# A three-layer decoder kernel on one core: larger gather pieces, another order around the expert stage, stores on another queue

### What is the reference?

```python
# 1 attention: gated scan over each sequence (gates = sigmoid, values = tanh)
params = einsum('btc,dc->btd', x, W) + b
h_t = gate_t * h_(t-1) + value_t
x = layernorm(x + h)
# 2 cross attention: wkv recurrence with decay over each sequence, keys x, values ctx
y_t = (e1 * aa + e2 * v_t) / (e1 * bb + e2)
x = layernorm(x + y)
# 3 product-key experts
h = einsum(silu(x @ W_up.T + b_up), W_down) + b_down       # 256 -> 1024 -> 128
q = h @ W_q.T; sim = q . keys                              # 8 heads, 2 halves, 45 keys
top 8 of each half, top 8 of the 64 sums -> indices        # 64 of 2048 experts a token
z = silu((h . down_embed[indices]) * softmax(scores))
out = sum z * up_embed[indices]
x = layernorm(x + out)
```

### What does the change do?

`gather` runs in 2 pieces of 16 tokens (it was 4 of 8), with output passes (`outp_rest`) of the group before in pairs or fours between them. On TensorE `spread(experts, 0)` stands between `down` and `sim`, and each `turn` comes one spread later. The result stores go to ScalarE's queue. The attention of group 2 moves from round 0 to the prologue, behind `slots(0)`, with bank 1 for its gates. Further: in the prologue `wkv1(0)` stands ahead of `attn(1)` on ScalarE, GpSimd's part of the wkv of group 0 goes to VectorE, and the last group is normed and stored one sequence at a time.

```diff
 SyncE
-                if not first_group(experts):
-                    store(experts - 1)
...
-            store(GROUPS - 2)
-            store(GROUPS - 1)
+            for r in range(PAR):
+                store_last(GROUPS - 1, r)
...
 GpSimd
-            wkv3(0)
             wkv3(1)
...
 ScalarE
+            def store(g):
+                act.wait_ge(s_ob, g * PAR + PAR + BASE)
+                act.dma_start(out.rearrange("(g r) t d -> g t r d", r=PAR)[g], ob[:, :, :]).then_inc(s_store, 16)
...
                 for n in range(1, 4):
                     up(mixers, n)
+                if not first_group(experts):
+                    store(experts - 1)
                 down(mixers)
                 spread(experts, 0)
                 spread(experts, 1)
-                if ahead is not None:
+                if attn_in_round(ahead):
                     attn(ahead)
-                turned(experts, 0)
                 for n in range(2, NBANK):
+                    turned(experts, n - 2)
                     spread(experts, n)
-                    turned(experts, n - 1)
...
+            wkv1(0)
             attn(1)
-            wkv1(0)
...
             slots(0)
+            attn(2)
...
             weigh(GROUPS - 1, 0)
+            store(GROUPS - 2)
             weigh(GROUPS - 1, 1)
...
 VectorE
-                if isinstance(g, int) and g < 2:
-                    dve.wait_ge(s_num, g * 2 + 2)
+                if g == 1:
+                    dve.wait_ge(s_num, 2)
...
-            out_stats(GROUPS - 1, 0)
-            out_stats(GROUPS - 1, 1)
-            out_norms(GROUPS - 1)
+            for r in range(PAR):
+                out_stats(GROUPS - 1, r)
+                out_norm_last(GROUPS - 1, r)
...
 TensorE
-            PIECES = 4
+            PIECES = 2
...
                         gather(experts, n, piece)
-                        outp_rest(experts - 1, n * PIECES + piece)
+                        outp_rest(experts - 1, (n * PIECES + piece) * 2, 2)
                 gather(experts, 2, 0)
-                outp_rest(experts - 1, 8)
+                outp_rest(experts - 1, 8, 2)
                 mean(mixers, 1)
...
                 gather(experts, 3, 0)
                 var(mixers, 1)
+                outp_rest(experts - 1, 12, 4)
                 gather(experts, 3, 1)
...
                 down(mixers)
+                spread(experts, 0)
                 sim(mixers, 0)
                 sim(mixers, 1)
-                spread(experts, 0)
                 spread(experts, 1)
-                if ahead is not None:
+                if attn_in_round(ahead):
                     attn(ahead)
-                turn(experts, 0)
                 for n in range(2, NBANK):
                     spread(experts, n)
-                    turn(experts, n - 1)
+                    turn(experts, n - 2)
                 z_step(mixers, 0)
+                turn(experts, NBANK - 2)
+                z_step(mixers, 1)
                 turn(experts, NBANK - 1)
-                z_step(mixers, 1)
```

More of the change, by code:

```diff
@@ L218, in decoder_kernel @@
         s_exp_step = sem("expert_vector_step")
+        s_last_step = sem("last_output_norm_step")
         s_out_step = sem("output_norm_step")
@@ L280, in decoder_kernel, with attn_in_round, gates_bank @@
         primed = (s_keep, s_y, s_slotT, s_abpT, s_zpart[2], s_g, s_a, s_ast, s_out, s_ob)
+        def attn_in_round(ahead):
+            return ahead is not None and ahead > 2
+        def gates_bank(g):
+            return ps_out[1] if g == 2 else ps_ln
         def first_group(g):
@@ L345, in turn_rows, with store_last @@
                                        ).then_inc(s_ohrT[n], 16)
[L347 to L350, removed]
+            def store_last(g, r):
+                sp.wait_ge(s_ob, g * PAR + r + 1 + BASE)
+                sp.dma_start(out[g * PAR + r, :, :], ob[:, r, :]).then_inc(s_store, 16)
             def one_round(experts, mixers, ahead):
@@ L379, in _ @@
             turn_rows(GROUPS - 1, 3)
-            store(GROUPS - 2)
-            store(GROUPS - 1)
-            sp.wait_ge(s_store, 16 * GROUPS + DMA_BASE)
+            for r in range(PAR):
+                store_last(GROUPS - 1, r)
+            sp.wait_ge(s_store, 16 * (GROUPS - 1 + PAR) + DMA_BASE)
         @block.gpsimd
@@ L413, in wkv3 @@
                 pool.wait_ge(s_ea, g + 1)
[L414 to L417, removed]
+                pool.wait_ge(s_ctx, g * 16)
                 nc.gpsimd.tensor_tensor(num, ea[:, W:2 * W], vT[:, :, :].rearrange("p k t -> p (k t)"), ALU.mult)
@@ L420, in wkv3 @@
                 nc.gpsimd.tensor_tensor(uk, ea[:, 0:W], aa[:, 0:W], ALU.mult).then_inc(s_num, 1)
-                pool.wait_ge(s_num, g * 2 + 1)
+                pool.wait_ge(s_num, 1)
                 nc.gpsimd.tensor_tensor(num, num, uk, ALU.add).then_inc(s_num, 1)
-            wkv3(0)
             wkv3(1)
@@ L441, in attn @@
             def attn(g):
-                gate_ps = ps_ln[:, :].rearrange("p (s t) -> p s t", t=T)
+                gate_ps = gates_bank(g)[:, :].rearrange("p (s t) -> p s t", t=T)
                 act.wait_ge(s_params, g * 2 + 1)
@@ L452, in attn @@
                     act.wait_ge(s_y, 1 + BASE)
+                if g == 2:
+                    act.wait_ge(s_y, 4 + BASE)
                 for k in range(KC):
@@ L468, in var, with out_stats_last @@
                 nc.scalar.activation(rstd[:, :], ps_ln[:, GT:2 * GT], ACT.Sqrt, bias=eps[:, 0:1]).then_inc(s_rstd, 1)
+            def out_stats_last(g, r):
+                act.wait_ge(s_vo, g * PAR + r + 1)
+                nc.scalar.activation(vo[:, r:r + 1], mv[:, r, 1:2], ACT.Sqrt, bias=eps[:, 0:1]).then_inc(s_ro, 1)
+            def store(g):
+                act.wait_ge(s_ob, g * PAR + PAR + BASE)
+                act.dma_start(out.rearrange("(g r) t d -> g t r d", r=PAR)[g], ob[:, :, :]).then_inc(s_store, 16)
             def silu_table():
@@ L596, in one_round @@
                         indices(mixers, 1)
+                turned(experts, NBANK - 2)
+                z_step(mixers, 0)
                 turned(experts, NBANK - 1)
-                z_step(mixers, 0)
                 z_step(mixers, 1)
@@ L604, in one_round @@
                     var(ahead, 0)
+                choose2(mixers)
                 z_step(mixers, 3)
-                choose2(mixers)
                 z_step(mixers, 4)
@@ L651, in _ @@
             weigh(GROUPS - 1, 0)
+            store(GROUPS - 2)
             weigh(GROUPS - 1, 1)
             spread(GROUPS - 1, 0)
-            for n in range(1, NBANK):
+            spread(GROUPS - 1, 1)
+            for n in range(2, NBANK):
+                turned(GROUPS - 1, n - 2)
                 spread(GROUPS - 1, n)
-                turned(GROUPS - 1, n - 1)
+            turned(GROUPS - 1, NBANK - 2)
             turned(GROUPS - 1, NBANK - 1)
-            out_stats(GROUPS - 1)
+            for r in range(PAR):
+                out_stats_last(GROUPS - 1, r)
         @block.vector
@@ L667, in carry_wait, with stepper @@
                 carriers[0] += 1
-            def stepper(step_sem, per_group, groups_before=0):
+            def stepper(step_sem, per_group, without=None):
                 count = [0]
@@ L676, in step @@
                     ins.then_inc(step_sem, 1)
-                    dve.wait_ge(step_sem, (g - groups_before) * per_group + count[0])
+                    turn = g - 1 if without is not None and g > without else g
+                    dve.wait_ge(step_sem, turn * per_group + count[0])
                     if before_plain:
@@ L689, in _ @@
             wkv_step, wkv_restart = stepper(s_wkv_step, 6)
-            num_step, num_restart = stepper(s_num_step, 2, 2)
+            num_step, num_restart = stepper(s_num_step, 2, 1)
             exp_step, exp_restart = stepper(s_exp_step, 8)
             out_step, out_restart = stepper(s_out_step, 3)
+            last_step, _ = stepper(s_last_step, 2)
             def flat2(t):
@@ L928, in out_norm, with out_norm_last @@
                                         ALU.subtract, ALU.mult).then_inc(s_ob, 1)
+            def out_norm_last(g, r):
+                dve.wait_ge(s_ro, g + r + 1)
+                last_step(0, nc.vector.reciprocal(vo[:, r:r + 1], vo[:, r:r + 1]))
+                dve.wait_ge(s_store, g * 16 + DMA_BASE)
+                nc.vector.tensor_scalar(ob[:, r, :], ps_out[r][:, 0:D], mv[:, r, 0:1], vo[:, r:r + 1],
+                                        ALU.subtract, ALU.mult).then_inc(s_ob, 1)
             def restart():
@@ L1041, in _ @@
             wcols(GROUPS - 1, 3)
-            out_stats(GROUPS - 1, 0)
-            out_stats(GROUPS - 1, 1)
-            out_norms(GROUPS - 1)
-            restart()
+            for r in range(PAR):
+                out_stats(GROUPS - 1, r)
+                out_norm_last(GROUPS - 1, r)
         @block.tensor
@@ L1062, in attn @@
                     for k in range(KC):
-                        last = mm((ps_ln, ps_out[0])[d // KC][:, (d % KC) * GT:(d % KC + 1) * GT],
```

(29 more changed lines are left out.)

### What does the profiler show before the change?

One profiled execution on the slowest core, in us unless ns is written; L12 is line 12 of the kernel. 1 busy time (PEld: TensorE's weight loads), 2 busy tenths in 40 slices (PEclk: granted clock), 3 DMA queues, 4 the chain that ended last, 5 costly groups with the idle time before them and its releaser, 6 DMA issues.

```text
span 426.0 us, 12817 instructions
## 1 busy us (share of the span) xinstructions
PE 344.2 (81%) x5592; PEld 288.3 (68%) x5592; DVE 288.7 (68%) x955; ACT 173.1 (41%) x328; POOL 18.8 (4%) x26
## 2 busy tenths in 40 slices
PE   4340696494899989999999899999996999971995
PEld 3230384354878767978887678788865888961795
DVE  2369645995857499899686998996869825381101
ACT  2351155392022278860152789500545771101610
POOL 7005001003000000000000000000000000000000
PEclk9775579596557999999999999999998999965999
DMA  8900100009498300369174004590830088438000
GB/s 263 342 29 0 49 2 1 2 3 385 81 158 122 79 2 27 135 266 194 35 119 106 3 2 168 240 192 3 149 76 3 2 355 157 90 71 155 3 2 25
DMA packets 76935, 43.61 MB, mean 102 GB/s; under 512 B 68944, under 2 KB 74064, under 8 KB 74576
## 3 DMA queue, kind: packets, MB, share of 16 engines
q1 hardware_dynamic: 76304, 42.79, 39.5%
q10 hardware_dynamic: 576, 0.01, 0.1%
HBM read 24.83 MB, written 1.18 MB: 61 GB/s over the span
## 4 chain that ended last, share of the span: by engine, by line
PE 67%; DVE 10%; ACT 10%; DMA 5%; issue 5%; SPq 3%; DVEq 0%; ACTq 0%
PE bank L1050 45%; PE bank L1232 8%; PE bank L1166 8%; PE bank L1213 4%; ACT Z L529 3%; SPq L344 2%; DMA xT<-xT_in 2%; PE bank L1140 2%; DVE sidx L794 1%; DMA oh_row<-a_scratch 1%; ACT AT L559 1%; ACT scr L518 1%; DMA wa<-attn_WT 1%; PE bank L1228 1%; DVE sval L789 1%
## 5 line engine op out<-in xcount | busy, mean ns | idle before, releaser
L1050 PEld LDWEIGHTS bank<-Z,oh_row 128*64 128x64 bf16 x3072 | 69.5, 130 | 20.8 <-issue 20.8
L1050 PE MATMUL bank<-Z,oh_row 128*64 128x16 bf16 x3072 | 75.1, 207 | 9.5 <-DVE oh_row L874 5.5
L529 ACT CAST Z<-bank 128x512 bf16<-128x512 f32 x96 | 50.1, 604 | 7.2 <-PE bank L1050 6.3
L1050 PE MATMUL bank<-hT,deT 128*128 128x256 f32 x128 | 36.9, 415 | 8.7 <-DVE sidx L794 8.7
L1050 PEld LDWEIGHTS bank<-hT,deT 128*128 128x128 f32 x128 | 31.8, 306 | 13.0 <-issue 11.0
L909 DVE TENSOR_TENSOR wcol<-oh_col,w 64x1536 bf16<-64x1536 bf16 x32 | 30.4, 949 | 12.8 <-PE bank L1050 12.3
L1232 PE MATMUL bank<-ue,A 128*128 128x256 f32 x160 | 38.2, 389 | 0.0
L1232 PEld LDWEIGHTS bank<-ue,A 128*128 128x128 f32 x160 | 36.7, 307 | 0.7
L1166 PE MATMUL bank<-ue,A 128*128 128x256 f32 x96 | 34.9, 462 | 0.0
L1213 PE MATMUL bank<-ident,AT 128*128 128x128 f32 x128 | 22.2, 299 | 14.1 <-ACT AT L559 9.2
L1050 PE MATMUL bank<-aa,wup 128*128 128x256 f32 x128 | 32.2, 411 | 0.5 <-DVE aa L708 0.5
(11 more groups left out here) (154 smaller groups left out, 535.3 us busy)
## 6 DMA issues: line engine op xcount, KB each, us to landing
oh_row<-a_scratch SPq DMA_DIRECT2D x16, 1024.0 KB, 7.6
ue<-up_embed SPq DMA_DIRECT2D x1, 2048.0 KB, 11.5
xT<-xT_in SPq DMA_DIRECT2D x4, 256.0 KB, 3.2
vT<-ctxT_in SPq DMA_DIRECT2D x4, 256.0 KB, 3.6
wup<-W_upT SPq DMA_DIRECT2D x1, 1024.0 KB, 7.7
deT<-down_embed_T SPq DMA_DIRECT2D x1, 1024.0 KB, 7.5
out<-AT SPq DMA_DIRECT2D x4, 256.0 KB, 2.4
wa<-attn_WT SPq DMA_DIRECT2D x1, 512.0 KB, 4.2
```

What stands on the lines that cost most here:

```text
L529: nc.scalar.copy(Z3[:, part, 2 * n:2 * n + 2, :].rearrange("p b t -> p (b t)"), ps_ring[n % 4][:, :]).then_inc(s_zpart[part], 1)
L1050: return nc.tensor.matmul(out_, lhsT, rhs, start=start, stop=stop)
```

### How fast was the old version?

| what | before |
|---|---|
| median of 3 runs | 429.79 us (429.6 to 431.17) |
| profiled execution, its time | 428.0 us |
| profiled execution, its span | 426.0 us |
| PE matmul busy | 344.2 us (81%) |
| DVE busy | 288.7 us (68%) |
| ACT busy | 173.1 us (41%) |
| POOL busy | 18.8 us (4%) |
| mean granted clock of TensorE | 0.88 |
| chain that ended last | PE 67%, DVE 10%, ACT 10%, DMA 5%, issue 5%, SP queue 3% |

### What was expected?

TensorE was taken to set the pace in the rounds, with two places outside that. Savings of 4 + 8 + 5 + 2 + 3 = 22 us, less 0.5 us a round, took 429.8 to about 409 us, range 401 to 418 us.

### What happened to the run time?

The kernel now needs 1.3% less time.

| | before | changed |
|---|---|---|
| median, runs of the same chip session | 430.48 us (4 runs) | 424.75 us (422.84 to 426.29, 4 runs) |
| ratio to before, 95% interval | | 0.9866 (0.9818 to 0.9914) |
| span of the profiled execution | 426.0 us | 420.9 us |

The kernel became 5.7 us faster, not 21, and the time lies outside the range of 401 to 418 us.

What follows compares the result with a forecast made beforehand.

Steps and rivals of the forecast that it cites:

- The store: Last group: issued from ScalarE's queue ahead of two transposing DMAs, the store ends most of TensorE's 9.18 us idle time; 8 us.
- The prologue: Before the first gather: ScalarE's exponentials go ahead of the second attention, VectorE's extra operations about even; 4 us less.
- the step that round 0 is then 2 us shorter: Round 0: its 3.72 us of third-attention matmuls move to the prologue; with a sooner wait for weighted columns, 2 us saved.
- less waiting between spreads and turns: Three rounds: less waiting between spreads and turns, counted with the one-by-one last norm, saves 3 us.
- the term of 5 us: Rounds 1 and 2, a little in last group: paired output passes save 0.29 us each, some eight pairs a round; 5 us.
- The similarities behind a spread: Each round: the similarities, which start VectorE's top-k, stand behind a spread; a cost of 0.5 us a round.
- the step by which the terms add: Whole kernel: the stretches follow one another in the chain, so the savings sum to 22 us.

### Why was the prediction wrong?

The main cause: outside the rounds the kernel gained about 11 us, near the forecast, but the rounds, where four changes were forecast to give about 8 us, became 6 us longer. These four are a gather in large pieces (16 tokens, output passes in pairs), each transposing turn one spread later, the similarities behind a spread, and the third attention moved to the prologue. From the first gather to the last group's gather the profiled execution took 249.3 us before the change and 255.3 us after it. With the four undone and the rest of the change kept it took 250.3 us, and the kernel 414.7 us, 10.1 us less than the changed kernel's 424.75 us. The two profiled executions differ by 8.5 us: 5.0 us in this stretch, 2.0 us in the prologue and 1.4 us at the end, where these edits do little. So 5 of the 10 us are shown to come from the four changes.

- **The store: right.** The prediction counted 8 us for a result store issued ahead of two transposing DMAs and not behind them. The store's move alone took the kernel before from 429.8 to 421.7 us, and the last group's stretch from its first gather to its first output pass from 54.8 to 46.7 us.

- **The prologue: right, a little small.** It counted 4 us for ScalarE's exponentials ahead of the second attention, with three operations more and no slowdown on VectorE about even. The first gather came 3.2 us earlier in the changed kernel, and 4.2 to 5.2 us earlier in four of five further kernels that kept the exponentials ahead. Some of that is chance: four kernels with the very same prologue reached the first gather after 96.8 to 98.7 us.

- **The third attention: it did go into TensorE's idle time ahead of the first gather, but the step that round 0 is then 2 us shorter failed.** Round 0 from `up` to the output pass became 3.0 us longer (40.7 to 43.7 us). The seventh of a round's eight spreads needs VectorE's weighted columns of the last quarter, and those come behind two top-k passes over the similarities. In the kernel before, that spread starts 29.38 us after the first `up` matmul, 1.5 us after its columns are done, so at most 1.5 us of the 3.72 us of matmuls were to be had. In the changed kernel it starts 28.99 us after `up`, just behind its columns, and with the attention back in round 0 alone it starts after 28.94 us: there the matmuls are free. Moved away, they left waits of 1.86 and 3.54 us, and the granted clock fell from 1.00 to 0.50 near the end of the second. With the attention back the clock stayed at 1.00, and the stretch took 41.7 us. The prediction had named the sooner wait for the weighted columns and still booked a gain.

- **The later turns: the step "less waiting between spreads and turns" (3 us with the one-by-one last norm) failed.** The wait that counts lies ahead of the seventh spread and is VectorE's (3.71 us in round 2 of the kernel before, 2.41 us in the changed one). A turn put off by one spread moves from that idle time to behind it. In round 2 the seventh spread starts 26.8 us after `up` with either order; from there to the output pass it took 11.0 us with late turns and 9.9 us with early ones. With the turns back alone, the kernel took 417.0 us; 3.9 us of the 7.7 us gained lie in the stretches with spreads and turns, the rest where this edit does little. The last norm, by itself, gave 0.9 us: from the last output pass to the end 19.4 to 19.5 us in five kernels that have it, 20.4 us in the two that don't; in the profiled run of the changed kernel a low clock (0.67 in the first 5 us of it) hid that.

- **The output passes in pairs: the size per pair was right, the term of 5 us was not.** In round 2 the gather went from 30.0 to 28.0 us. But round 0 has no output passes and its gather grew to 30.4 to 30.7 us with large pieces, against 28.0 to 28.6 us with small ones (8 tokens, as before), in four kernels each. In the gathers of rounds 1 and 2, large pieces brought gaps in TensorE's stream, and within 2 us of such a gap the granted clock fell to half for 3 to 7 us in round 1 of all four kernels with large pieces (29.0 to 30.7 us there) and in round 2 of one (31.1 us); in the four with small pieces it stayed at 1.00 (30.0 us). Summed over the three gathers, four kernels with large pieces took 87.8 to 90.5 us and four with small ones 88.0 to 88.7 us: no gain.

- **The similarities behind a spread: a cost, as counted, of 0.2 to 0.3 us a round and not 0.5.** With their order put back alone, the seventh spread started that much sooner after `up`. The stretches to the output pass shrank by 1.2, 0.3 and 0.3 us, but 1.0 us of the first lies behind the seventh spread, where the granted clock was low for a shorter time. The kernel's time (423.2 us) did not tell it apart.

These costs overlap, since attention, turns and similarities all act on the same wait: undone one at a time, the four changes gave 4.0, 7.7, 1.5 and (for the small pieces) 3.3 us, which is more than the 10.1 us of all four. And the step by which the terms add, because the stretches follow one another, failed for the same reason: where VectorE sets the start of a spread, TensorE's savings ahead of it are worth nothing.

What stays open: why larger pieces give gaps. The gaps that were counted out lie at whole multiples of 128 matmuls (last section), so the instruction stream is likely; what makes one block late was not tried by itself. Why round 0's gather, which has no output passes, is 2 us longer with large pieces is not shown either. A part of the difference between single edits is chance: kernels with large pieces scatter by 3.5 to 5.9 us between runs, those with small pieces by 1.6 to 2.3 us, and the kernel before, which has small pieces too, by 3.9 us.

### What carries over to other kernels?

Ask of each stretch what ends its last wait before a saving in it is counted; work that fills a wait for another engine is free, and an operation put off across that wait is not. A DMA that another engine waits for goes on a queue where nothing slow stands ahead of it: this alone was worth 8.1 us here. After a change with many parts, run the parts that act outside the loop without those inside: here that was 10 us better than the whole.

### What did the runs show of the hardware?

TensorE's stream has gaps at even distances. In round 0 of the changed kernel, between the gap that ends at 104.50 us and the next at 117.56 us stand 335 + 4 + 45 = 384 matmuls, three times 128, then 128 to the gap after; with the four changes of the rounds undone, 272 + 4 + 108 = 384 between its two. In round 1 of the changed kernel, 44 + 4 + 4 + 76 = 128 lie between the gaps of 0.59 and 0.34 us. Each matmul has a weight load, so 128 are 256 instructions, and the profile's page lists 44 instruction packets of 0.72 MB together, some 16 KB each. The Trainium skill, in "Runtime: NRT & Kernel Launch", section "Instruction fetch mechanics", says that instructions are refilled in 16 KiB blocks of 256 and that crossing a block is "mostly hidden". The block fits the trace; hidden it is not always, with gaps of 0.16 to 2.46 us. Large pieces are not needed for such gaps, nor busy DMA engines: in the last group's gather, whose second half has no output passes between its pieces, gaps of 0.32 to 1.32 us stand in all eight kernels, in the one with the four changes undone 0.41 us at 368.88 us while the DMA share was 0.00.

In the gather of round 0 the granted clock stayed low. From 100 to 125 us TensorE was busy most of the time, nearly all of it in 128x16 matmuls, and the granted clock stayed at 0.50 (1.2 GHz) in every kernel; it rose to 1.00 (2.4 GHz) only in the `up` matmuls behind the gather. In the gathers of rounds 1 and 2, where output passes stand between the pieces, it stayed at 1.00 in all four kernels with small pieces and fell to 0.50 in round 1 of all four with large ones, behind gaps of 0.59 to 0.81 us that the small ones don't have. Not every such gap did this: in round 2 of three of the four, gaps of 0.60 to 0.84 us left it at 1.00.
